# Second routing batch widened to 24 row tiles, with VectorE's drain in another order

## The edit

The second batch takes the four row tiles of chunk 13 too (32 to 55), and the third keeps 9. By the same bound the expert tiles are 11, 12 and 15. On VectorE the statistics of chunk 13 come right after its rows and the mask of the second batch after softplus of chunk 15; the first expert step comes ahead of the state sum of chunk 14, the list of the second batch comes earlier, and later steps are regrouped. The class tokens' output projection and residual go with those of chunk 15, in columns of their own. GpSimd issues the last batch's scatters all together behind the stores of expert tile 11. ScalarE and TensorE take their pieces in a matching order.

```diff
-BATCH = [(0, 32), (32, 52), (52, NT)]
+BATCH = [(0, 32), (32, 56), (56, NT)]
...
-        h2T = sb("h2T", [128, CW])
+        h2T = sb("h2T", [128, CW + 128])
...
             def rows(k):
-                pe.wait_ge(s_h2, k + 1)
+                pe.wait_ge(s_h2, k + 1 if k < G - 1 else G + 1)
...
             def class_out():
                 pe.wait_ge(s_zc, G)
-                pe.wait_ge(s_hrow, 2 * G)
                 for half in range(2):
                     for i in range(2):
-                        m = pe.matmul(psO[:, 64 * half:64 * half + 64], wo[:, 2 * half + i, :],
+                        m = pe.matmul(psO[:, 384 + 64 * half:448 + 64 * half], wo[:, 2 * half + i, :],
...
             def class_row():
-                pe.wait_ge(s_h2, G + 1)
-                pe.matmul(psR[:, 0:IW], h2T[:, 0:128], iw[:, :], start=True, stop=True).then_inc(s_tr, 1)
+                pe.matmul(psR[:, 2 * IW:3 * IW], h2T[:, CW:CW + 128], iw[:, :], start=True, stop=True).then_inc(s_tr, 1)
... TensorE
             out_proj(G - 2)
-            expert_step(5)
+            for a in range(5, 7):
+                expert_step(a)
             rows(G - 2)
-            for a in range(6, 9):
+            for a in range(7, 11):
                 expert_step(a)
             out_proj(G - 1)
-            expert_step(9)
-            rows(G - 1)
-            expert_step(10)
             class_out()
             expert_step(11)
+            rows(G - 1)
             class_row()
-            expert_step(12)
+            for a in range(12, 15):
+                expert_step(a)
             ranks(2, G)
-            for a in range(13, NXT + 3):
+            for a in range(15, NXT + 3):
                 expert_step(a)
... ScalarE
             rstd(G - 1)
-            route_rstd(1, G - 3)
...
             bc_and_z(G - 1)
+            route_rstd(1, G - 2)
+            decay(G - 1)
             route_exp(1)
-            decay(G - 1)
             gelu_tables()
...
             class_columns(G - 2)
-            expert_step(5)
+            for a in range(5, 7):
+                expert_step(a)
             copy_rows(G - 2)
-            for a in range(6, 9):
+            for a in range(7, 11):
                 expert_step(a)
             class_columns(G - 1)
-            expert_step(9)
+            expert_step(11)
             copy_rows(G - 1)
-            expert_step(10)
-            expert_step(11)
-            act.wait_ge(s_tr, 2 * G + 1)
-            nc.scalar.activation(hrow[:, NT - 1, 0:IW], psR[:, 0:IW], ACT.Copy).then_inc(s_hrow, 1)
+            nc.scalar.activation(hrow[:, NT - 1, 0:IW], psR[:, 2 * IW:3 * IW], ACT.Copy).then_inc(s_hrow, 1)
+            expert_step(12)
+            expert_step(13)
             log_exp_tables()
             route_rstd(2, G + 1)
             route_exp(2)
             gelu_tables()
-            for a in range(12, NXT + 2):
+            for a in range(14, NXT + 2):
                 expert_step(a)
... VectorE
             inputs(G - 2)
+            stats(G - 3)
+            softplus(G - 1)
             route_mask(1)
-            softplus(G - 1)
             norm_rows(0)
             norm_rows(1)
             route_ranks(1)
...
             times_c(G - 2)
+            expert_step(0)
             state_sum(G - 2)
-            expert_step(0)
             inputs(G - 1)
             expert_step(1)
+            route_list(1)
+            expert_step(2)
+            residual(G - 2)
             scan(G - 1)
-            residual(G - 2)
-            expert_step(2)
+            expert_step(3)
             times_c(G - 1)
-            expert_step(3)
+            expert_step(4)
             state_sum(G - 1)
-            expert_step(4)
-            stats(G - 3)
-            route_list(1)
             expert_step(5)
             stats(G - 2)
+            expert_step(6)
+            expert_step(7)
             residual(G - 1)
-            expert_step(6)
             class_residual()
-            expert_step(7)
+            expert_step(8)
             stats(G - 1)
-            expert_step(8)
             class_stats()
+            expert_step(9)
+            expert_step(10)
             route_mask(2)
-            expert_step(9)
+            expert_step(11)
             route_gate(2)
-            expert_step(10)
             route_ranks(2)
             route_slots(2)
-            expert_step(11)
+            expert_step(12)
             route_list(2)
-            expert_step(12)
... GpSimd
-            late_rows = list(range(*BATCH[LAST]))
             for a in range(NXT):
                 store(a)
-                if a == 10:
+                if a == 11:
                     pool.wait_ge(s_slots, LAST + 1)
-                if 10 <= a < 13:
-                    for t in late_rows[(a - 10) * 5:(a - 9) * 5]:
+                    for t in range(*BATCH[LAST]):
                         scatter(LAST, t)
```

More of the change, by code:

```diff
@@ L673, in copy_rows @@
                 for j, src in enumerate((psR, psO)):
-                    act.wait_ge(s_tr, 2 * k + j + 1)
+                    act.wait_ge(s_tr, 2 * k + j + 1 if k < G - 1 else 2 * G + 1)
                     nc.scalar.activation(hrow[:, TT * k + 2 * j:TT * k + 2 * j + 2, 0:IW],
@@ L879, in residual @@
             def residual(k):
-                dve.wait_ge(s_op, k + 1)
+                dve.wait_ge(s_op, k + 1 if k < G - 1 else G + 1)
                 if k >= 1:
@@ L919, in class_residual @@
                 dve.wait_ge(s_op, G + 1)
-                dve.wait_ge(s_tr, 2 * G)
-                nc.vector.tensor_scalar(h2T[:, 0:128].rearrange("p (c h b) -> p h c b", h=2, b=HB),
-                                        psO[:, 0:128].rearrange("p (h c b) -> p h c b", h=2, b=HB), clsp, None,
+                nc.vector.tensor_scalar(h2T[:, CW:CW + 128].rearrange("p (c h b) -> p h c b", h=2, b=HB),
+                                        psO[:, 384:512].rearrange("p (h c b) -> p h c b", h=2, b=HB), clsp, None,
                                         ALU.add).then_inc(s_h2, 1)
```

## What the kernel has to compute

```python
h = tok(x, W, b, class_token, pos_embed)              # 128 x 65 x 128: 64 patches (K = 2352) and a class token
h = h + mixer(layernorm(h))                           # in_proj, conv of 3, silu, scan over 65 tokens x 8 states, out_proj
h = h + experts(layernorm(h))                         # top-1 of 6 experts

# experts, per image
probs = softmax(x @ w_gating);  idx1 = argmax(probs)
gate1 = gate1 / (gate1 + gate2 + 1e-9)
out   = gate1 * (gelu(layernorm(x) * gamma @ w1[idx1]) @ w2[idx1])     # 128 -> 512 -> 128
```

## Baseline

| | |
|---|---|
| time, median of 3 runs | 606.76 us |
| profiled execution, its own time / span | 606.91 us / 604.9 us |
| TensorE busy in the span (matmul) | 539.5 us, 89% |
| VectorE / ScalarE / GpSimd busy | 389.6 / 253.1 / 164.2 us |
| granted TensorE clock over the span | 0.954 |
| scatter of one row tile to the scratch (L1177), mean of 65 | 1379 ns |
| one expert tile on TensorE, undisturbed: transposes of every second tile at 532.64 and 540.43 us | 3.89 us a tile |
| TensorE busy from 410 to 430 us, 430 to 450, 450 to 470 | 17.16, 17.91, 18.00 of 20 us |
| TensorE busy from 501 to 516 us, and from 516 to 587 us | 4.90 of 15 us, 70.92 of 71 us |

### Profiler output for the unedited kernel

The page is one execution under the profiler, slowest core; times in us unless marked ns, Lnnn a source line. Parts: engine busy times, 40 slices in busy tenths (PEclk is TensorE's granted clock), DMA queues, the critical chain, the costliest instruction groups (busy, mean ns, idle before and its releaser), DMA issues.

```text
span 604.9 us, 7179 instructions
## 1 busy us (share of the span) xinstructions
PE 539.5 (89%) x1961; PEld 301.6 (50%) x1961; DVE 389.6 (64%) x833; ACT 253.1 (42%) x495; POOL 164.2 (27%) x145
## 2 busy tenths in 40 slices
PE   6899989999999999999989899648989893999990
PEld 2334334444443444444434344236878783888880
DVE  1121877879879889889999798977883630222220
ACT  0134534544444445355344453572434542344430
POOL 0000000000000000000038782007877476355443
PEclk9899999999999999999999899956999998899996
DMA  8978999999999999999999997876556665676620
GB/s 340 361 245 191 329 268 300 347 264 296 326 262 317 304 242 363 290 261 360 281 267 371 262 344 220 194 212 148 158 160 189 166 200 158 199 204 197 189 91 0
DMA packets 47271, 149.41 MB, mean 247 GB/s; under 512 B 7072, under 2 KB 20051, under 8 KB 45184
## 3 DMA queue, kind: packets, MB, share of 16 engines
q1 hardware_dynamic: 41648, 138.36, 76.0%
q0 software_dynamic: 4512, 8.87, 4.3%
q10 hardware_dynamic: 1072, 1.73, 0.8%
HBM read 138.55 MB, written 11.10 MB: 247 GB/s over the span
## 4 chain that ended last, share of the span: by engine, by line
PE 56%; DMA 16%; DVE 13%; issue 5%; DVEq 4%; SPq 2%; ACT 1%; ACTq 1%; POOL 1%; POOLq 0%
PE ps L397 24%; DMA ring<-x_main 10%; PE ps_up L526 9%; PE ps L538 9%; DVEq L773 4%; DMA bc_scratch<-bcs 3%; DMA par<-late 2%; DVE dB L845 2%; PE ps L484 2%; PE ps L405 2%; DVE dB L839 2%; PE ps L462 1%; PE ps_up L441 1%; PE ps L517 1%; PE ps_up L436 1%
## 5 line engine op out<-in xcount | busy, mean ns | idle before, releaser
L397 PE MATMUL ps<-ring,wt 128*128 128x512 f32 x576 | 273.5, 611 | 10.2 <-DMA wt<-w_main 6.0
L1177 POOL DMA_INDIRECT expert_scratch<-hrow,slot x65 | 89.7, 1379 | 372.8 <-DVE slot L1016 353.6
L397 PEld LDWEIGHTS ps<-ring,wt 128*128 128x128 f32 x576 | 104.2, 192 | 137.7 <-issue 120.4
L1185 POOL DMA_INDIRECT tokens_out<-ys,ring x76 | 74.3, 978 | 58.4 <-DVE ys L1084 39.8
L526 PE MATMUL ps_up<-wt,ring 128*128 128x256 f32 x304 | 77.2, 400 | 2.5 <-ACT wt L702 1.9
L1084 DVE SCALAR_TENSOR_TENSOR ys<-ps,ring 128x128 f32<-128x128 f32 x76 | 23.1, 345 | 78.2 <-PE ps L549 78.2
L538 PE MATMUL ps<-ring 128*128 128x256 f32 x304 | 72.7, 382 | 0.3 <-ACT wt L715 0.3
L891 DVE TENSOR_TENSOR_SCAN dB<-dA,dB 128x2080 f32<-128x2080 f32 x16 | 71.9, 4492 | 1.5
L668 ACT ACTIVATE dA<-delta,acol 128x256 f32<-128x256 f32 x128 | 52.8, 495 | 33.2 <-DVE delta L903 33.2
L526 PEld LDWEIGHTS ps_up<-wt,ring 128*128 128x128 f32 x304 | 58.1, 202 | 10.1 <-issue 3.1
L538 PEld LDWEIGHTS ps<-ring 128*128 128x128 f32 x304 | 58.5, 193 | 8.8 <-issue 0.6
(11 more groups left out here) (165 smaller groups left out, 496.8 us busy)
## 6 DMA issues: line engine op xcount, KB each, us to landing
ring<-x_main SPq DMA_DIRECT2D x96, 768.0 KB, 12.5
bcr<-bc_scratch SPq DMA_DIRECT2D x32, 1040.0 KB, 11.0
ring<-w SPq DMA_DIRECT2D x76, 256.0 KB, 3.0
ring<-expert_scratch SPq DMA_DIRECT2D x38, 138.0 KB, 2.8
ring_rem<-x_rem SPq DMA_DIRECT2D x16, 96.0 KB, 16.0
tokens_out<-ys,ring POOLq DMA_INDIRECT x76, 3.1
wt<-w_main ACTq DMA_DIRECT2D x6, 192.0 KB, 9.4
expert_scratch<-hrow,slot POOLq DMA_INDIRECT x65, 6.4
```

The lines of the kernel that those rows point to most:

```text
L397: m = pe.matmul(psT[c % 2][:, :], wt[:, t, :], ring[:, t // SK, (t % SK) * CW:(t % SK + 1) * CW], start=(t == 0), stop=False)
L1177: nc.gpsimd.indirect_dma_start(out=xsd, out_offset=bass.IndirectOffsetOnAxis(ap=slot[:, t:t + 1], axis=0), in_=hrow[:, t, :], in_offset=No ...
L1185: nc.gpsimd.indirect_dma_start(out=out.rearrange("b l d -> (b l) d"), out_offset=bass.IndirectOffsetOnAxis(ap=x[:, O_TK:O_TK + 1].bitcast( ...
```

## Forecast, written ahead of the run

TensorE bounds the drain with 38 unchanged expert tiles of 3.89 us plus its pauses, so only pauses could move. Terms 3 + 3 - 3 took 606.8 to 609.8 us, 8 times in 10 between 605.5 and 614 us.

## Timing with the edit

Change in run time: +0.6%.

The changed kernel took 610.61 us (median of 8 runs, 609.19 to 613.05) beside 606.91 us for the kernel before: ratio 1.006, 95% interval 1.0039 to 1.008. In a second comparison, on another occasion, it was 1.0098 (1.0068 to 1.0129). The change makes the kernel slower by 0.6 to 1%.

A forecast was written before the change was run, and what follows sets the result against it.

The forecast's parts named there:

- The mask behind softplus makes the first tiles late: Start of the drain, VectorE: the second batch's 3.2 us mask comes on top; tiles 2 and 3 about 3 us later.
- The state sum behind the wait for tile 0: VectorE, start of the drain: chunk 14's sum, 2.5 us and a final 0.5 us, makes later rows about 3 us later.
- 3 us back from the regrouped later steps: Later drain: routing list and residual no longer hold tile 9, last rows are copied once; taken as 3 us back.
- the list of the second batch no longer holds tile 9: Later drain: the routing list stops delaying tile 9; with the residual and the single copy, 3 us back.
- most of the tiles' waits on normalised rows might go: Strongest opposing case, drain: half of 21.9 less 10.1 us goes, bringing 603 us; faster was given 0.18.
- The pause at the boundary stays: TensorE between second and third batch: the load chain moves by two tiles without shortening; the 10.1 us stay.

## Review

### Why the prediction held, and the step whose size was off

The main cause of the slowdown is the order of two pieces of work on VectorE at the start of the drain: the mask of the second batch now stands behind softplus of chunk 15, and the state sum of chunk 14 behind the wait for tile 0's result. Brought into the kernel before alone, with its old batches, they made it 1.0104 times as long (interval 1.0078 to 1.0129), and the whole change made it 1.0098 times as long (1.0068 to 1.0129) on the same chip. Two measures are used below. The lateness of a tile is counted from the last projection matmul of chunk 15, against the kernel before. The lateness at the third routing is that of the first up projection behind the rank matmuls of the third batch, less 3.89 us for each of the two tiles that the wider second batch puts ahead of it.

**The mask behind softplus makes the first tiles late: right.** The forecast said that the mask of the second batch, 3.2 us, had stood in a time in which VectorE waited for ScalarE anyway, and would now come on top. In the changed kernel VectorE stands still for 2.96 us ahead of softplus, and tile 0's transposes come 3.35 us later, counted from the last projection matmul of chunk 15. Moved alone in the kernel before, the mask delayed tile 0 by 3.13 us. At the third routing, some 70 us later, 1.8 us are left with the mask moved alone, but that is the clock's doing: tile 2 was still 3.12 us late, and then the projections between tiles 2 and 3 took 5.17 us at a granted clock of 0.71, 6.42 us at 0.57 in the kernel before. Moved back in the changed kernel, the mask gave back 1.5 us at tile 2 and 2.0 us at the third routing.

**The state sum behind the wait for tile 0: right, with a size that depends on what follows.** The forecast took 3 us, the whole length of the sum. Put back ahead of the wait in the changed kernel, it took VectorE's wait for tile 0's result from 6.58 to 3.59 us, and tile 5 no longer waited for its rows, 1.80 us in the changed kernel; at the third routing 2.07 us were back. In the kernel before, bringing it in on top of the mask made the third routing later by 6.17 - 1.83 = 4.34 us. Of these, 1.5 us are again the clock between tiles 2 and 3 (6.65 us against 5.17 us with the mask alone); the other 2.9 us are close to the forecast, tile 5 waiting 1.80 us for its rows and TensorE's wait for the residual of chunk 14 rising from 0.82 to 1.68 us. Both orders together cost 6.2 us there, and the forecast said 6 us. Undone in the changed kernel they gave back only 4.0 us, so this agreement holds for the kernel before.

**3 us back from the regrouped later steps: too large, the step that failed.** With both orders alone the third routing came 6.17 us late, with the whole change 4.46 to 4.89 us, so 1.3 to 1.7 us come back; some 0.9 us of it if the clock between tiles 2 and 3 (5.87 and 6.28 us against 6.65 us) is taken out. No row of the kernel before stood behind the 3 us: its wait of tile 9, which was to go, was 1.52 us in all. The forecast said that the list of the second batch no longer holds tile 9. The wait of tile 9 did shrink, from 1.52 to 0.50 us, but the list now stands ahead of tile 6, which waits 1.53 us: the wait moved. That most of the tiles' waits on normalised rows might go, which would have made the kernel faster, did not come either: they rose from 21.9 to 29.0 us in all, and without the boundary of the batches from 11.8 to 20.0 us. (The 603 us given for that case are 603.9 us by the forecast's own terms: 609.8 less half of 11.8.)

**The pause at the boundary stays: nearly right.** The forecast left TensorE's pause between the second and third batch at 10.1 us. The chain in which SyncE issues the last weights, six pad stores and the next rows moved with the two tiles, as forecast. The pause is 9.0 us and not 10.1 us. Most of this is the transfer of the last pad store, 2.39 us against 3.09 us; with the old batches and one or both orders moved the pause was 9.4 us, so the wider batch explains at most a part. The first two projections behind it took 3.41 and 2.35 us, 3.30 and 1.73 us in the kernel before (granted clock from 528 to 531 us 0.72, 1.00 before), so that 0.7 of the 1.1 us is lost.

The sum was 3 + 3 - 3 = 3 us. The runs give 6.2 us for the two orders, 1.3 to 1.7 us back, and a few tenths back at the boundary; the drain of the profiled execution is 4.3 us longer, and the times differ by 3.7 us in one comparison and 6.0 us in the other. That the forecast of 609.8 us came so close to the 610.6 us of the first is in part luck: the second difference is twice the 3 us.

One thing stays open in part. With both orders put back in the changed kernel, the trace shows the third routing only 0.46 us late, but the kernel still took 1.0052 times as long (1.0031 to 1.0072): the rest of the change isn't free without the two orders. In that profile tile 2 is still 2.17 us late, as the statistics of chunk 13 and a mask of 24 row tiles stand ahead of softplus and ScalarE's decay ahead of the routing's exponentials; a higher clock between tiles 2 and 3 (5.39 us against 6.42 us) hides 1.0 us of it. And TensorE's clock was 0.83 in the 10 us behind the third routing, where the next up projection took 3.49 us instead of 1.97. What makes the clock fall there and not in the changed kernel, where nearly the same waits of TensorE (1.10 and 0.85 us) left it at full speed, was not found, and how the 3 us are shared among these was not measured.

### What to carry to other kernels

Look at what an engine does in a time in which it would wait anyway: moving 3 us of work out of such a wait and in front of the first tiles made those tiles late by nearly all of it, though no work was added. Likewise keep long work ahead of a wait for another engine's result, not behind it. With one profile of each kernel, subtract what a different clock gave or took before you call a lateness recovered: here it was 1.25 of the 3.1 us. And compare the drains from an instruction that both kernels share; here the spans were 2.4 us apart and the drains 4.3 us.

### What the runs showed of the hardware

A scatter that GpSimd issues took 0.96 us as a rule, but 4 to 5 us when VectorE was in a scan of 128x2080 values. GpSimd and VectorE after, timelines from 411 us:

```profile
411.21 5.07 POOL L1174 DMA_INDIRECT expert_scratch<-hrow,slot  x1 [46.99 <-DVE slot L1013]
416.58 0.95 POOL L1174 DMA_INDIRECT expert_scratch<-hrow,slot  x1 [0.30 <-issue]
```

```profile
411.02 4.49 DVE L889 TENSOR_TENSOR_SCAN dB<-dA,dB 128x2080 f32<-128x2080 f32 x1
```

The scatter started 0.19 us behind the scan and ended 0.77 us after the scan's end; a later one took 4.02 us beside the scan of chunk 15. In every trace the first scatter of the second batch took 5.1 us. The Trainium skill, page SBUF — State Buffer, section Who interferes with whom, says that a VectorE instruction with two inputs in SBUF contends with a GpSimd instruction that reads SBUF, that the shared port pair is an exclusive lock, and that issue order decides who blocks; the trace agrees for the scan, with 5.07 us against 0.95 us. It did not decide this case: with the same scatters and the old batches the two orders alone cost as much as the whole change.

The clock after a pause was also less regular than expected: of the eight-matmul projections behind the third routing, with nearly the same waits ahead of them (1.09 to 1.26 us and 0.62 to 0.86 us), the first took 1.96 or 1.97 us in six profiles, those of the kernel before and of the changed one among them, but 3.40 us with the mask moved alone in the kernel before and 3.49 us with both orders put back in the changed one.
